# A loop that turns at another place, and reads of a scratch tensor that are cut and moved

## The chip, the core and the metric

The kernel runs on one core of a Trainium2 chip. The core has five engines that run their own instruction streams and meet at semaphores: TensorE (PE in the profile; PEld is its weight load), VectorE (DVE), ScalarE (ACT), GpSimd (POOL) and SyncE (SP), which here issues every DMA. Sixteen DMA engines move the data between the chip's memory (HBM) and the core's SBUF. The metric is the device time of one execution in microseconds (us).

## The reference

The input x has 16 images of 192 channels of 128 x 128 pixels. Two layers follow each other, each with a group normalization in front (32 groups of 6 channels, so the statistics of a whole image's group are needed before its pixels can be used) and a residual:

```python
x = x + depthwise_conv3x3(gn(x))     # one 3x3 kernel for all channels
x = x + layer1(gn(x))
# layer1: 1x1 conv 192 -> 48 channels ("mixed"), then
#   16 channels: 1x1 conv
#   16 channels: fractional Fourier transform, work on magnitude and phase, transform back
#   16 channels: real 2-D Fourier transform, work on magnitude and phase, transform back
#   1x1 conv 48 -> 192
```

Everything is float32.

## The kernel before

The images are worked on one after the other. An image lies in SBUF as `image` (rows of pixels on the partitions, channels and columns along them), except that the first 48 channels of x stand in `early`, a part of the big buffer `area`. For each image:

1. **Convolution.** ScalarE subtracts the mean of each group (`centre`, L736), TensorE convolves it by three banded matmuls for each half group (`conv`, L495 to L497), VectorE adds the result to x (L1059; this is y), and takes the statistics of y and, during the first groups of a quarter, those of the next quarter's x (L1011). At the fifth group of a quarter TensorE averages these statistics (`x_average`, L480, which waits for VectorE's aggregate L1017), at the sixth their variance (`x_variance`, L485). There are 32 groups. PSUM has room for three groups, so TensorE may run some groups ahead of VectorE.
2. **y through HBM.** SyncE stores each finished group to the HBM tensor `y_px` (L385). For the mixing y has to come back with the channels on the partitions. `y_in(b)` waits until the stores of a part are in and issues its reads: parts 0 and 1 are the channels 0 to 63 and 64 to 127, read into `wide` on partitions 0 to 63 and 64 to 127 (two DMAs each, one for each half of the pixels, "side"; L375). The last 64 channels, in three parts, go into `narrow`: side 0 on partitions 0 to 63, side 1 on 64 to 127 (L379). The bounds of the parts are in `Y_PARTS`:
```python
Y_PARTS = [(0, 64), (64, 128), (128, 156), (156, 186), (186, 192)]
```
A part is read two groups after its last one; the last two parts are read behind the last store.
3. **Mixing.** 16 steps of 2 x 512 pixels (`mix_step`; L528 for the 128 wide channels, L532 for the 64 narrow ones). Only the first 8 steps (`KEPT`) have been read so far. The others are read late by SyncE: `wide_late` (L404, 128 channels, 4 steps) and `narrow_late` (L409), in between its stores of the mixed channels x1 to HBM (`out_steps`, L398). Step 8 waits for `wide_3` and `narrow_3`, step 12 for `wide_4` and `narrow_4`. Narrow data of later steps take the place of the earlier ones, so `narrow_late` stands behind the first four mixed steps. ScalarE copies each step out of PSUM (L758).
4. **x1 back.** When all of x1 is stored, SyncE reads it with the image's rows on the partitions (L424), and the transforms begin with L557.
5. **Transforms and the last 1x1 convolution** (`final`, L718; VectorE adds it to `image`, L1240). A third of the image at a time is stored to `out` (L437), and the next image is loaded in its place (L442). In the last units TensorE also takes `x_average` and `x_variance` of the next image's first quarter, and VectorE its `x_rstd` (L1000 to L1004).

Each engine's program is a loop over the images. TensorE, VectorE and SyncE loop over 15 images (`Fori(0, N - 1)`) with a copy of the body for the last image behind the loop; ScalarE and GpSimd loop over 16. So TensorE and VectorE jump back 14 times and fall through once. TensorE's body is `one_image`, from `conv` to `final`. Nothing else orders the work: each engine runs its instructions as written, and each DMA waits only for what SyncE waits for before it.

Of the kernel before, what the change touches and what calls it, by code (L numbers as in the profile page):

```python
# [8 lines left out]
N, C, H, W = 16, 192, 128, 128  # L9
# [125 lines left out]
def build(nc, x, tables, once, at, l0_w, l0_b, w1, w1_t, ws, ws_b, wf_in, wf_b, ww_t, ww_b,  # L135
# [6 lines left out]
    with ctx:  # L142
# [3 lines left out]
        def sem(name):  # L146
            return ctx.enter_context(nc.semaphore(name))
# [12 lines left out]
        STEPS, PX = 16, 512  # L160
        KEPT = 8
        at_s1 = STEPS * 2 * PX
        wide = area[:, 0:at_s1].rearrange("p (i s x) -> p i s x", s=2, x=PX)
# [54 lines left out]
        y_px = nc.dram_tensor("y_px", [C, H * W], f32, kind="Internal").ap()  # L218
# [49 lines left out]
            "abs_sum", "abs_done", "t_turned", "t_turned_act", "t_turned_dve", "final", "final_out", "link")}  # L268
        loaded = [[sem(f"loaded{q}_{i}") for i in range(LOADS)] for q in range(Q)]
        stored = [[sem(f"stored{q}_{i}") for i in range(LOADS)] for q in range(Q)]  # L270
        Y_PARTS = [(0, 64), (64, 128), (128, 156), (156, 186), (186, 192)]
        Y_LAST = [(c1 + CG - 1) // CG - 1 for _, c1 in Y_PARTS]
        y_stored = [sem(f"y_stored{b}") for b in range(len(Y_PARTS))]
        CATS = [(c, c + 2) for c in range(C0, C1, 2)] + [(0, C0)]
# [10 lines left out]
        def group(g):  # L285
            return slice(g * CG, (g + 1) * CG)
# [63 lines left out]
        def _(sp):  # L350
# [16 lines left out]
            def y_out_and_in(n):  # L367
                def y_in(b):
                    c0, c1 = Y_PARTS[b]
                    groups = Y_LAST[b] - (Y_LAST[b - 1] if b else -1)  # L370
                    sp.wait_ge(y_stored[b], n * 16 * groups + 16 * groups)
                    if c1 <= 128:
                        src = y_px[c0:c1].rearrange("c (s i x) -> c s i x", s=2, x=PX)
                        for side in range(2):
                            sp.dma_start(wide[c0:c1, 0:KEPT, side, :], src[:, side, 0:KEPT, :]).then_inc(S["wide_in"], 16)  # L375
                    else:
                        for side in range(2):
                            at_px = side * STEPS * PX
                            sp.dma_start(area[64 * side + c0 - 128:64 * side + c1 - 128, at_s1:at_s1 + KEPT * PX],  # L379
                                         y_px[c0:c1, at_px:at_px + KEPT * PX]).then_inc(S["narrow_in"], 16)  # L380

                for g in range(G):
                    sp.wait_ge(S["y_out"], n * G + g + 1)
                    part = min(b for b in range(len(Y_PARTS)) if g <= Y_LAST[b])
                    sp.dma_start(y_px[group(g)].rearrange("c (h w) -> h c w", w=W), image[:, group(g), :]).then_inc(y_stored[part], 16)  # L385
                    for b in range(3):
                        if g == Y_LAST[b] + 2:
                            y_in(b)
                y_in(3)
                y_in(4)  # L390

            def x1_out_and_in(n):
                top = x1_px.rearrange("o (s i x) -> o s i x", s=2, x=PX)

                def out_steps(a, b):
                    sp.wait_ge(S["mixed_copied"], n * STEPS + b)
                    for side in range(2):
                        sp.dma_start(top[:, side, a:b, :], wide[64 * side:64 * side + C1, a:b, 0, :]).then_inc(S["x1_stored"], 16)  # L398

                def wide_late(k, name):  # L400
                    steps = slice(KEPT + 4 * k, KEPT + 4 * k + 4)
                    src = y_px[0:128].rearrange("c (s i x) -> c s i x", s=2, x=PX)
                    for side in range(2):
                        sp.dma_start(wide[:, steps, side, :], src[:, side, steps, :]).then_inc(S[name], 16)  # L404

                def narrow_late(k, name):
                    for side in range(2):
                        at_px = (side * STEPS + KEPT + 4 * k) * PX
                        sp.dma_start(area[64 * side:64 * side + 64, at_s1 + 4 * k * PX:at_s1 + 4 * (k + 1) * PX],  # L409
                                     y_px[128:C, at_px:at_px + 4 * PX]).then_inc(S[name], 16)  # L410

                wide_late(0, "wide_3")
                for a in range(0, STEPS - 2, 2):
                    out_steps(a, a + 2)
                    if a == 2:
                        narrow_late(0, "narrow_3")
                        wide_late(1, "wide_4")
                    if a == 6:
                        narrow_late(1, "narrow_4")
                out_steps(STEPS - 2, STEPS - 1)  # L420
                out_steps(STEPS - 1, STEPS)
                sp.wait_ge(S["x1_stored"], n * 288 + 288)
                for i, (c0, c1) in enumerate(CATS):
                    sp.dma_start(cat[:, c0:c1, :], x1_px[c0:c1].rearrange("c (h w) -> h c w", w=W)).then_inc(cat_in[i], 16)  # L424

            with sp.Fori(0, N - 1) as n:
# [5 lines left out]
                for third in range(3):  # L432
                    sp.wait_ge(S["final_out"], n * NF + READY[third])
                    done = [k for k, c in enumerate(ALL_PARTS) if third * C // 3 < c.stop <= (third + 1) * C // 3]
                    for k in done:
                        c = ALL_PARTS[k]
                        sp.dma_start(out_v[n, :, c, :], image[:, c, :]).then_inc(stored[k // LOADS][k % LOADS], 16)  # L437
                    for k in done:
                        if k >= LOADS:
                            c = ALL_PARTS[k]  # L440
# [14 lines left out]
        def _(pe):  # L455
# [27 lines left out]
            def x_variance(n, q):  # L483
                pe.wait_ge(S["x_dev"], n * Q + q + 1)
                mm(ps[:, 5, 0:GQ], tab("average"), dev[:, 0:GQ], start=True, stop=True)\  # L485
                    .then_inc(S["x_var"], 1)
# [13 lines left out]
            x_average(0, 0)  # L500
            x_variance(0, 0)

            def one_image(n, more):
                for q in range(Q):
                    for g in range(GQ):
                        conv(n, q * GQ + g)
# [32 lines left out]
                    mm(ps[rows, 1, 64:65], w1s[:, 0, :], col1[:, 1, 0:1], start=True, stop=False, skip_group_check=True)  # L539
                    last = mm(ps[rows, 1, 64:65], w1s[rows, 1, :], col1[rows, 1, 1:2], start=False, stop=True, skip_group_check=True)  # L540
                last.then_inc(S["mix_bias"], 1)
                pe.wait_ge(S["wide_in"], n * 64 + 64)
                pe.wait_ge(S["narrow_in"], n * 96 + 96)
                for i in range(STEPS):
                    mix_step(i)
                pe.wait_ge(S["mix_ready"], n + 1)


                def plane_1(u):
                    k, p = divmod(u, PAIRS)  # L550
                    if u >= 4:
                        pe.wait_ge(S["plane_1_out"], n * 2 * PAIRS + u - 3)
                    for i, (c0, c1) in enumerate(CATS):
                        if c0 == FIRST[k] + 2 * p:
                            pe.wait_ge(cat_in[i], n * 16 + 16)
                    for i in range(2):
                        last = mm(ps[:, PLANE_BANK[u % 4], i * 256:(i + 1) * 256], cat[:, FIRST[k] + 2 * p + i, :],  # L557
                                  tab("dft_h") if k else real_row("frft"), start=True, stop=True)
                    last.then_inc(S["plane_1"], 1)
# [149 lines left out]
                for u, (c, m, w, v) in enumerate(FINAL_UNITS):  # L709
# [13 lines left out]
                    if more and u == NF - 1:  # L723
                        x_variance(n + 1, 0)

            with pe.Fori(0, N - 1) as n:
                one_image(n, True)
            one_image(N - 1, False)

        @block.scalar  # L730
        def _(act):
# [550 lines left out]
```

## Time and profile before

| what | value |
|---|---|
| median of 3 runs | 6217.65 us (6212.98 to 6220.03) |
| the profiled execution | 6215.07 us; span from first to last instruction 6213.3 us |
| TensorE busy | 5450.0 us, 88% of the span |
| VectorE busy | 3562.7 us, 57% |
| ScalarE, GpSimd busy | 1850.8 us (30%), 782.2 us (13%) |
| data DMAs | 907.70 MB, 54.8% of the 16 DMA engines' time |

One execution is profiled. Its rows give the start and length of every instruction, the idle time of the engine ahead of it and what ended that idle time, as the semaphores show it. The granted clock of TensorE (PEclk) is given as a share of full speed. An image takes some 386 us, so one image can be read for all; what differs between the first, the inner and the last image is where the loops begin and end.

### The profile page before, as it was taken

To read this page: it belongs to the slowest core of one execution; us is meant where nothing else is said; L and a number is where in the kernel's file an instruction comes from. 1 tells how busy PE (TensorE), PEld (TensorE's weight loads), DVE (VectorE), ACT (ScalarE), POOL (GpSimd) and SP (SyncE) were. 2 spreads that over 40 slices of the span, in tenths; PEclk is the share of its full clock that TensorE was granted. 3 is DMA by queue.
4 is the path that set the end of the run, shared out by engine and by line. 5 is a ranking of instruction groups with operands and counts; after the bars stand their busy time and mean duration, and the time that the engine had idled before them with its cause. 6 is when DMAs were issued, how large, how long until landed. Compare 5 with 4: busy or idle time off the path is not lost.

```text
span 6213.3 us, 79619 instructions
## 1 busy us (share of the span) xinstructions
PE 5450.0 (88%) x27096; PEld 3963.5 (64%) x27096; DVE 3562.7 (57%) x6691; ACT 1850.8 (30%) x2864; POOL 782.2 (13%) x613
## 2 busy tenths in 40 slices
PE   7798897988979889798898988889888898898978
PEld 4484864848657486574855748557485674856747
DVE  6554575546745467464674646646466464564744
ACT  1321413214132241422414223142231422314232
POOL 0200302003020020200202002020020300203011
PEclk9899998999989999899998999989999899999989
DMA  7357193671936719366192761927628285282852
GB/s 189 106 155 205 27 249 97 166 200 28 246 93 177 189 38 241 88 189 178 47 240 81 198 169 53 237 78 204 163 71 231 66 219 147 81 226 61 229 138 82
DMA packets 1381345, 913.38 MB, mean 147 GB/s; under 512 B 30936, under 2 KB 1276200, under 8 KB 1374632
## 3 DMA queue, kind: packets, MB, share of 16 engines
q1 hardware_dynamic: 1380904, 907.70, 54.8%
q8 instruction: 252, 4.13, 0.3%
q14 instruction: 189, 1.55, 0.1%
HBM read 454.59 MB, written 452.98 MB: 146 GB/s over the span
## 4 chain that ended last, share of the span: by engine, by line
issue 87%; POOL 10%; PE 2%; POOLq 0%; DVE 0%; ACT 0%; DVEq 0%; ACTq 0%
POOL area L876 2%; POOL area L872 2%; POOL area L880 2%; POOL area L890 2%; POOL area L884 1%; POOL area L922 1%; PE ps L718 1%; PE ps L658 0%; PE ps L659 0%; PE ps L674 0%; PE ps L675 0%; PE ps L605 0%; PE ps L706 0%; PE ps L624 0%; POOLq L875 0%
## 5 line engine op out<-in xcount | busy, mean ns | idle before, releaser
L872 POOL TENSOR_TENSOR area<-area 128x512 f32<-128x512 f32 (+1 forms) x96 | 128.3, 1336 | 4542.9 <-ACT area L780 4542.9
L1106 DVE COPY area<-ps 128x512 f32<-128x512 f32 x128 | 125.5, 1019 | 992.9 <-PE ps L574 992.9
L718 PE MATMUL ps<-blk_o,area 98*128 98x128 f32 x6144 | 692.4, 275 | 0.0
L718 PEld LDWEIGHTS ps<-blk_o,area 98*128 98x128 f32 x6144 | 688.6, 192 | 0.0
L495 PE MATMUL ps<-image,band 128*128 128x384 f32 x1536 | 626.3, 489 | 0.0
L496 PE MATMUL ps<-image,band 128*128 128x381 f32 x1536 | 616.7, 483 | 0.0
L497 PE MATMUL ps<-image,band 128*128 128x381 f32 x1536 | 616.7, 483 | 0.0
L1059 DVE SCALAR_TENSOR_TENSOR image<-ps,rstd,image 128x768 f32<-128x768 f32 x384 | 388.1, 1011 | 357.2 <-PE ps L497 357.2
L1062 DVE BATCH_NORM_STATS2 yparts<-image 128x6 f32<-128x384 f32 x1024 | 522.4, 552 | 17.5
L1240 DVE TENSOR_TENSOR image<-image,ps 128x1024 f32<-128x1024 f32 x384 | 469.1, 1222 | 105.5 <-PE ps L718 82.7
L528 PE MATMUL ps<-area,w1s 128*64 128x512 f32 x1024 | 309.5, 686 | 164.4 <-DMA area<-y_px 164.3
L496 PEld LDWEIGHTS ps<-image,band 128*128 128x128 f32 x1536 | 291.8, 190 | 203.5
L497 PEld LDWEIGHTS ps<-image,band 128*128 128x128 f32 x1536 | 291.8, 190 | 199.7
L658 PE MATMUL ps<-table,area 128*65 128x256 f32 (+1 forms) x1024 | 337.7, 413 | 81.0 <-POOL area L890 75.9
L495 PEld LDWEIGHTS ps<-image,band 128*128 128x128 f32 x1536 | 287.0, 190 | 183.0
L557 PE MATMUL ps<-table,area 128*128 128x256 f32 x1024 | 310.5, 440 | 84.8 <-DMA area<-x_px 84.8
L758 ACT ACTIVATE area<-ps,bias 128x512 f32<-128x512 f32 x256 | 176.0, 687 | 639.3 <-PE ps L532 639.3
L1011 DVE BATCH_NORM_STATS2 parts<-image 128x6 f32<-128x384 f32 x768 | 365.3, 545 | 0.8 <-DMA image<-x 0.8
L736 ACT ACTIVATE image<-image,nmean 128x768 f32<-128x768 f32 x384 | 322.3, 921 | 126.3 <-DVE rstd L1004 126.3
L741 ACT ACTIVATE tiny<-ps,eps_t 128x8 f32<-128x8 f32 x64 | 17.1, 268 | 1060.5 <-PE ps L485 1060.3
L1114 DVE RECIPROCAL area<-area 128x512 f32<-128x512 f32 (+1 forms) x96 | 323.5, 3370 | 3.3
L659 PE MATMUL ps<-table,area 128*65 128x256 f32 (+1 forms) x1024 | 325.3, 401 | 0.0
(182 smaller groups left out, 8916.6 us busy)
## 6 DMA issues: line engine op xcount, KB each, us to landing
y_px<-image SPq DMA_DIRECT2D x512, 384.0 KB, 5.0
out<-image SPq DMA_DIRECT2D x256, 768.0 KB, 7.6
image<-x SPq DMA_DIRECT2D x192, 768.0 KB, 9.2
area<-y_px SPq DMA_DIRECT2D x128, 1024.0 KB, 11.8
area<-x SPq DMA_DIRECT2D x64, 768.0 KB, 8.4
x_px<-area SPq DMA_DIRECT2D x224, 192.0 KB, 2.8
area<-y_px SPq DMA_DIRECT2D x64, 512.0 KB, 9.8
area<-x_px SPq DMA_DIRECT2D x256, 128.0 KB, 2.5
```

The lines of the kernel that those rows point to most:

```text
L495: mm(o, band[:, 1, :], x, start=True, stop=False)
L496: mm(o[:, :, 1:W], band[:, 0, :], x[:, :, 0:W - 1], start=False, stop=False)
L497: last = mm(o[:, :, 0:W - 1], band[:, 2, :], x[:, :, 1:W], start=False, stop=True)
L658: mm(o, planes_of(k, 0)[:, 2 * p + i, :], real_row(name), start=True, stop=False)
L659: last = mm(o, planes_of(k, 1)[:, 2 * p + i, :], imag_row(name), start=False, stop=True)
L718: last = mm(o[:, :, :, i], turned[0:T, (2 * v + bank) * (w // 2) + i, :], blk_o[0:T, c:c + m, :], start=i == 0, stop=True, skip_group_chec ...
L736: nc.scalar.activation(x, x, ACT.Identity, bias=nmean0[:, g:g + 1]).then_inc(S["centred"], 1)
L1011: linked[2] = v.bn_stats(parts[:, g, 6 * j:6 * j + 6], x_of(c, c + 3))
L1059: v.scalar_tensor_tensor(y, o, rstd0[:, g:g + 1], xc, ALU.mult, ALU.add).then_inc(S["y_out"], 1)
L1062: last = v.bn_stats(yparts[:, i, 6 * j:6 * j + 6], image[:, g * CG + 3 * j:g * CG + 3 * j + 3, :])
L1114: v.reciprocal(lot(j, 3), lot(j, 3)).then_inc(S["inverse"], 1)
L1240: v.tensor_tensor(y, y, o, ALU.add).then_inc(S["final_out"], 1)
```

## The change

Three edits. First, TensorE's body is cut in two, `to_mixed` (convolution and mixing) and `to_out` (transforms and last convolution); the loop runs `to_out(n)` and `to_mixed(n + 1)`, with `to_mixed(0)` ahead of it and `to_out(N - 1)` behind it. The order of TensorE's work is the same. Second, the last 64 channels are read in four parts, with bounds at 174 and 186, and the third last part is read two groups behind its last one. Third, `y_in(0)` reads the first 64 channels for all 16 steps, in four DMAs instead of two; `wide_late` reads channels 64 to 127 alone, and SyncE waits for all narrow reads before the first of it.

```diff
-        Y_PARTS = [(0, 64), (64, 128), (128, 156), (156, 186), (186, 192)]
+        Y_PARTS = [(0, 64), (64, 128), (128, 156), (156, 174), (174, 186), (186, 192)]
...
                         for side in range(2):
-                            sp.dma_start(wide[c0:c1, 0:KEPT, side, :], src[:, side, 0:KEPT, :]).then_inc(S["wide_in"], 16)
+                            for i in ((0, KEPT) if b == 0 else (0,)):
+                                sp.dma_start(wide[c0:c1, i:i + KEPT, side, :], src[:, side, i:i + KEPT, :]).then_inc(S["wide_in"], 16)
...
-                    for b in range(3):
+                    for b in range(4):
                         if g == Y_LAST[b] + 2:
                             y_in(b)
-                y_in(3)
                 y_in(4)
+                y_in(5)
...
-                    src = y_px[0:128].rearrange("c (s i x) -> c s i x", s=2, x=PX)
+                    src = y_px[64:128].rearrange("c (s i x) -> c s i x", s=2, x=PX)
                     for side in range(2):
-                        sp.dma_start(wide[:, steps, side, :], src[:, side, steps, :]).then_inc(S[name], 16)
+                        sp.dma_start(wide[64:128, steps, side, :], src[:, side, steps, :]).then_inc(S[name], 16)
...
+                sp.wait_ge(S["narrow_in"], n * 128 + 128)
                 wide_late(0, "wide_3")
...
-            def one_image(n, more):
+            def to_mixed(n):
...
-                pe.wait_ge(S["wide_in"], n * 64 + 64)
-                pe.wait_ge(S["narrow_in"], n * 96 + 96)
+                pe.wait_ge(S["wide_in"], n * 96 + 96)
+                pe.wait_ge(S["narrow_in"], n * 128 + 128)
                 for i in range(STEPS):
                     mix_step(i)
                 pe.wait_ge(S["mix_ready"], n + 1)
 
+            def to_out(n, more):
...
+            to_mixed(0)
             with pe.Fori(0, N - 1) as n:
-                one_image(n, True)
-            one_image(N - 1, False)
+                to_out(n, True)
+                to_mixed(n + 1)
+            to_out(N - 1, False)
```

TensorE's program before, around the end of its loop. L718 is the last convolution, L485 the variance for the next image, L726 the loop, L495 the convolution (here in the copy for the last image); an ISA row is a wait.

```order
L718 MATMUL ps<-blk_o,area 128x128 x8
L484 ISA
L485 MATMUL ps<-dev,table 128x8
L726 REGISTER_ALU
L726 COMPARE_AND_BRANCH
L495 MATMUL ps<-area,band 128x384
L496 MATMUL ps<-area,band 128x3x127
L497 MATMUL ps<-area,band 128x3x127
```

The same place after the change; the convolution is L497 to L499 here, the variance L487.

```order
L721 MATMUL ps<-blk_o,area 128x128 x8
L486 ISA
L487 MATMUL ps<-dev,table 128x8
L491 ISA
L497 MATMUL ps<-area,band 128x384
L498 MATMUL ps<-area,band 128x3x127
L499 MATMUL ps<-area,band 128x3x127
```

The branch is gone from between the variance and the convolution. It now stands behind the last mixing step (L530 and L534; L560 is the first matmul of the transforms, before L557):

```order
L522 ISA
L530 MATMUL ps<-area,w1s 64x512 x2
L534 MATMUL ps<-area,w1s 64x512 x2
L548 REGISTER_ALU
L730 REGISTER_ALU
L730 COMPARE_AND_BRANCH
L560 MATMUL ps<-table,area 128x256 x6
```

SyncE's program before, from the store of the second last group to the first late read. `area` is the buffer that holds `wide` and `narrow`; the first number of a shape is the count of channels.

```order
L385 DMA y_px<-image 128x6x128
L383 ISA
L385 DMA y_px<-image 128x6x128
L371 ISA
L379 DMA area<-y_px 30x4096 x2
L371 ISA
L379 DMA area<-y_px 6x4096 x2
L404 DMA area<-y_px 128x4x512 x2
```

And after the change, from the same store on:

```order
L386 DMA y_px<-image 128x6x128
L371 ISA
L380 DMA area<-y_px 18x4096 x2
L384 ISA
L386 DMA y_px<-image 128x6x128
L371 ISA
L380 DMA area<-y_px 12x4096 x2
L371 ISA
L380 DMA area<-y_px 6x4096 x2
L413 ISA
L405 DMA area<-y_px 64x4x512 x2
```

A read of 18 channels now stands ahead of the last store, two of 12 and of 6 behind it, and a wait (L413) ahead of the late read of 64 channels.

## Rows read from the trace of the kernel before

**Rows 1.** List of waits: engine, line, releaser: us in total, times, longest.
```profile
PE ps L528 <- DMA area<-y_px: 164.3, 47, 6.2
PE ps L557 <- DMA area<-x_px: 84.8, 16, 5.4
PE ps L495 <- ACT area L736: 78.1, 16, 7.2
ACT L736 <- issue: 76.8, 15, 6.1
```

**Rows 2.** Timeline, start of second image: start, length, instruction, count, [idle before, releaser].
```profile
419.83 0.94 ACT L736 ACTIVATE area<-area,nmean 128x768 f32<-128x768 f32 x1 [36.12 <-DVE dev L1027]
419.85 0.39 PE L485 MATMUL ps<-dev,table 128*128 128x8 f32 x2
...
423.22 0.17 DVE L1004 TENSOR_TENSOR rstd<-rstd,newt 128x8 f32<-128x8 f32 x1
...
425.76 1.64 PE L495 MATMUL ps<-area,band 128*128 128x384 f32 x2 [5.52 <-ACT area L736]
...
432.24 1.02 DVE L1059 SCALAR_TENSOR_TENSOR image<-ps,rstd,area 128x768 f32<-128x768 f32 x1 [8.85 <-PE ps L497]
...
445.78 0.59 DVE L1017 BATCH_NORM_AGGREGATE xmv<-parts 128x2 f32<-128x12 f32 x7
...
447.33 0.28 PE L480 MATMUL ps<-xmv,table 128*128 128x8 f32 x2
...
555.20 0.41 PE L513 MATMUL ps<-ymv,table 128*128 128x32 f32 x2 [2.41 <-DVE ymv L1074]
```

**Rows 3.** Timeline, start of the last image, behind the loop.
```profile
5815.67 0.39 PE L485 MATMUL ps<-dev,table 128*128 128x8 f32 x2
...
5816.64 0.91 PE L495 MATMUL ps<-area,band 128*128 128x384 f32 x2 [0.58 <-ACT area L736]
...
5825.57 0.56 DVE L1011 BATCH_NORM_STATS2 parts<-image 128x6 f32<-128x384 f32 x1 [0.80 <-DMA image<-x]
...
5943.90 0.41 PE L513 MATMUL ps<-ymv,table 128*128 128x32 f32 x2 [2.41 <-DVE ymv L1074]
```

**Rows 4.** Timeline, TensorE, start of the first image.
```profile
41.62 1.65 PE L495 MATMUL ps<-area,band 128*128 128x384 f32 x2 [0.37 <-ACT area L736]
```

**Rows 5.** Timeline, ScalarE, behind its last jump back.
```profile
5775.83 1.28 ACT L736 ACT_TABLE_LOAD   x1 [3.66 <-issue]
```

**Rows 6.** Timeline, SyncE, end of the second image's convolution.
```profile
550.02 0.36 SPq L385 DMA_DIRECT2D y_px<-image  x1
...
553.87 0.36 SPq L385 DMA_DIRECT2D y_px<-image  x1
554.37 3.39 SPq L379 DMA_DIRECT2D area<-y_px  x4
```

**Rows 7.** Timeline, TensorE, second image's mixing steps 0, 8 and 12.
```profile
566.93 1.97 PE L528 MATMUL ps<-area,w1s 128*64 128x512 f32 x4 [5.87 <-DMA area<-y_px]
...
587.49 1.97 PE L528 MATMUL ps<-area,w1s 128*64 128x512 f32 x4 [2.81 <-DMA area<-y_px]
...
598.91 1.08 PE L528 MATMUL ps<-area,w1s 128*64 128x512 f32 x4 [1.77 <-DMA area<-y_px]
```

**Rows 8.** Stretches: engines' busy us (count), PEclk, DMA share, GB/s (last).
```profile
488.00:496.00 8.00, 8.00 (x26) 4.75 (x25) 5.21 (x17) 4.59 (x6) 0.00 (x0) 1.00 1.07 214
503.00:523.00 20.00, 20.00 (x66) 12.04 (x65) 16.56 (x50) 6.15 (x9) 0.00 (x0) 1.00 0.34 99
555.00:561.00 6.00, 2.16 (x12) 1.84 (x12) 2.97 (x16) 0.29 (x1) 0.00 (x0) 0.63 1.04 241
561.00:566.00 5.00, 0.06 (x1) 0.00 (x0) 1.48 (x4) 0.00 (x0) 0.00 (x0) 0.50 0.97 104
567.00:570.00 3.00, 3.00 (x8) 0.52 (x8) 0.00 (x0) 0.00 (x0) 0.00 (x0) 0.50 1.04 384
```

**Rows 9.** DMA issues from 542 to 543, then 546 to 547: KB each, us to landing.
```profile
y_px<-image SPq DMA_DIRECT2D x1, 384.0 KB, 5.1
...
y_px<-image SPq DMA_DIRECT2D x1, 384.0 KB, 2.7
```

## The prediction

> **What bounds the kernel now.** TensorE is the busy engine, so what counts is where it stands still. I read the list of waits first, then the timeline of one image of sixteen (the second, 420 to 805 us), then the DMA rate in stretches of it. The list names three places that the edits touch [rows 1]: 164.3 us in front of L528 (the mixing of channels) for reads of y, 84.8 us in front of L557 (the first matmul behind the mixing) for x1, and 78.1 us in front of L495 (the first convolution of an image) "for ScalarE".
>
> The third is put down to the wrong cause. In the second image ScalarE's centring ended at 420.77, TensorE's last matmul at 420.24, and the convolution began at 425.76 [rows 2]. The last image begins in the copy of the code behind the loop, without a jump back, and there the same wait is 0.58 us [rows 3]; in the first it is 0.37 [rows 4]. So (78.1 - 0.58 - 0.37) / 14 = 5.5 us per image is TensorE's jump back to the head of its loop. ScalarE's own jump shows alike: 76.8 us over 15, up to 6.1, in which it waited for nothing that the profile shows [rows 1]; its shortest is 3.66 [rows 5]. The Trainium skill (Runtime: NRT & Kernel Launch, Instruction fetch mechanics) has a reason: instructions are prefetched in sequence, and a taken branch out of the window fetches its target anew. By that rule VectorE's long loop pays as TensorE's does, so that the edit wins less than TensorE's own jump; no row shows VectorE's.
>
> Behind the pause the first pair of matmuls takes 1.64 us [rows 2], without it 0.91 [rows 3]: the granted clock has fallen to its lower level. From the last matmul of the old image (L485) to the first on the finished convolution (L513) it is 419.85 to 555.20 = 135.35 us with the jump [rows 2] and 5815.67 to 5943.90 = 128.23 without [rows 3]: 7.1 us per jump.
>
> **The turn moved to the trip.** The jump now stands between the last mixing step and L557, where TensorE waits for x1 anyway: 84.8 / 16 = 5.3 us [rows 1]. A jump of 5.5 beside a wait of 5.3 leaves 0.2 to 0.3 uncovered, 14 x 0.25 = 3.5 us. If that cover were gone a jump would cost its 5.5.
>
> In front of the convolution not all of the 7.1 us is won, since VectorE jumps back there too, and that edit leaves it. VectorE's last instruction of the old image ends at 423.39; its first of the new one starts at 432.24, when the convolution is there [rows 2], so its jump may cost anything from nothing to 8.85 us without being seen. I take ScalarE's mean, 76.8 / 15 = 5.1 [rows 1], the nearest row. Then VectorE starts at 428.5. From there its chain through three groups to the aggregate that TensorE waits for (L480) takes what it took before, 432.24 to 446.37 = 14.1 us [rows 2], so the aggregate is there at 442.6. TensorE comes there from the centring: 420.8 + 0.1, then five groups of 3.85 (the last two stores of y are issued at 550.02 and 553.87 [rows 6], one per group), 440.2; it waits 2.4 us. L480 stands at 442.7 instead of 447.33 [rows 2]: 4.6 us won, and 14 x 4.6 = 64.4. With a jump of 6.1 it is 3.6 each, with 3.7 it is 6.0, with nothing the full 7.1, with 8.85 some 0.9. What is late next is VectorE, not the loads of x: the one wait for x in the run is 0.80 us, in the last image, 9.9 us behind L485 [rows 3], and in the others VectorE starts later than there.
>
> **The last reads of y.** Before, 30 channels (two DMAs of 480 KB) were issued at 554.37 and six (two of 96 KB) before 557.76, and TensorE went on at 566.93 [rows 6, 7]. From 555 to 561 the DMA engines moved 241 GB/s (the last store and the 30 channels), but from 561 to 566, while the six were under way and 2 MB of late reads stood behind them, only 104 GB/s at a full busy share; from 567 it was 384 [rows 8]. Six channels took 5 us, as long as thirty. So a piece costs about 4.8 us whatever its size, and pieces queue. The reason is in the rows of wider reads: y into 64 partitions came at 214 GB/s, into 128 at 384 [rows 8]; the fewer partitions, the slower.
>
> The Trainium skill (SBUF — State Buffer, Door 1: The DMA port swizzle) says that bandwidth follows how many of 16 ports the partitions reach, 64 reaching eight, about 218 GB/s. Our 214 agrees. Six channels a side reach two ports, four of the six rows one port: 64 KB at its 27.2 GB/s, 2.4 us a side and 4.8 for both, an estimate from that page, by which cutting a piece finer wins nothing; the 5 us of the row agree.
>
> Now there are three pieces, of 18, 12 and 6. The first goes out behind the store of 550.02, at 550.4 [rows 6]. With 1.6 us from issue to start, 1.2 for the last store, which gets between, and three pieces of 4.6 (18 and 12 are lighter than 30) it ends at 550.4 + 1.6 + 1.2 + 13.8 = 567.0; TensorE started 0.9 behind the end (566 to 566.93), so 567.9 to 568.5 against 566.93. I take +1.3 us per image. If a piece goes by bytes (197 KB at 214 GB/s, 0.9 us) and only the late reads slowed it, TensorE goes on at 557.8 + 1.6 + 0.9 + 0.9 = 561.2, just behind its matmuls on the weights, which end at 566.93 - 5.87 = 561.06 [rows 7]: -5.7. Upwards: another piece's 5 plus the 1.5 to 2.4 that the last store is delayed behind the first piece (a store behind the 28 channels took 5.1 to land, the next 2.7) [rows 9], +6.5.
>
> **The added wait on SyncE** (for all narrow reads) holds the first late read until about 568. Behind it stand that read, needed at mixing step 8, and the store of x1, due only when two mixing steps are done. It costs nothing: the read is 1 MB, 4.9 us at 214 GB/s, at some 576, while step 8 was reached at 587.49 - 2.81 = 584.7 [rows 7]. Without that cover it would be up to its 4.9.
>
> **The late reads halved.** Half the bytes, but half the partitions: 2.1 MB at 384 GB/s is 5.4 us, 1.05 MB at 214 is 4.9. So the waits of 2.81 us at step 8 and 1.77 at step 12 [rows 7] keep most of their size. The narrow read of step 8 stands ahead of the wide one in the queue and gains only what that took from it. Together I take -0.5; bounds 0 and -6 (both waits and the half clock behind the first).
>
> **64 channels for all sixteen steps** adds 2 MB to the convolution: 2.1 MB at 214 GB/s is 9.8 us. Behind the first read the DMA engines stand idle 66% of 503 to 523, 13.2 us [rows 8], and nothing but the next read waits for these stores. I cost it at nothing. With the convolution 4.6 us earlier the slack is about 0; what spills over has a second gap before 550, where a store landed in 2.7 us [rows 9]. If it spilled past that, each microsecond would be 16 us.
>
> **Sum**, against the profiled execution (6215.07 us, span 6213.3): -64.4 + 3.5 + 16 x (1.3 - 0.5) = -48.1, so 6167.0. The median of the runs is 2.6 higher than that execution; with it the forecast is 6169.
>
> **Rivals.**
> The late reads were the brake: the narrow ones land at once when nothing follows them. For it: 2 MB were queued right behind, and the rate rose when the narrow ones were in. Against: with nothing but stores behind, 28 channels also held a store back by 2.4 us [rows 9]. Then step 0 gains 5.7 and the rest 0.5: 6215.1 - 64.4 + 3.5 - 16 x 6.2 = 6055; half of it, 6105.
>
> VectorE's jump is short: the full 7.1 is won, 6215.1 - 99.4 + 3.5 + 12.8 = 6132. For it: no row shows that jump, and ScalarE's shortest is 3.66 [rows 5]. Against: ScalarE and TensorE pay over 5 on the mean.
>
> Slower: the three pieces queue at the end of the convolution. With +6.5 at step 0 it is 6215.1 - 64.4 + 3.5 + 16 x 6.0 = 6250. It decides from (64.4 - 3.5) / 16 = 3.8 us net per image. For it: the six channels' 5 us; against: the first piece starts 4 us earlier than anything did.
>
> The move does not do what it says: the new jump begins only when x1 has landed, or its code comes slower beside those loads. Then 14 x 5.3 = 74 come back, about 6238. Against: ScalarE's jump of the same length ran beside nothing that waited.
>
> **How the numbers follow.** Forecast 0.66, brake by late reads 0.13, short jump of VectorE 0.12, queued pieces 0.06, uncovered jump 0.03. The forecast's own range is 6120 to 6203 (jump of VectorE 3.7 to 6.1, step 0 from -1 to +2.5). The range 6085 to 6204 adds the short jump and half of the brake; left out are the two slow cases and the rest. Faster by over 0.2% (12 us, what a measurement here can tell) 0.87: the first three but for a tail of the forecast; within it 0.07; slower 0.06.
>
> **What would show it.** Right: L495 starts 0.6 us behind L485 in every image, without the slow pair, L480 waits 2 to 3 us for VectorE's aggregate in the first quarter of 14 images, L557's wait is about 5.5, L528's sum near 164 + 16 x 0.8 = 177. Wrong: L528's sum under 100 (the brake), L480 without a wait (short jump), L557 waiting 8 or more, or L528 over 230. A DMA queue that is still full when the second wide read of the convolution is issued would break the cover.

## The result, and the profile after

The changed kernel takes 6114.51 us (median of 6107.48 to 6122.23) where the kernel before takes 6218.56; the ratio is 0.9835 with a 95% interval of 0.9818 to 0.9852. The forecast was 6169 us: 104 us were won, where the sum had 48.

The profiled execution has a span of 6105.7 us, against 6213.3. Its list of waits (engine, line, releaser: us in total, times, longest) answers to [rows 1]; the edits shift each line by two to five.

```profile
PE ps L530 <- DMA area<-y_px: 115.4, 47, 3.8
PE ps L560 <- DMA area<-x_px: 94.1, 16, 7.1
...
DVE image L1064 <- issue: 39.4, 7, 7.3
...
PE ps L482 <- DVE xmv L1022: 32.1, 28, 14.2
...
PE ps L497 <- DVE image L1064: 19.5, 14, 3.0
...
PE ps L497 <- ACT area L741: 9.1, 16, 0.6
```

The first convolution's 78.1 us for ScalarE are 9.1. VectorE's own jump, which no row of before showed, stands there as 39.4 us over 7 images, 5.6 each, and TensorE waits for VectorE at L482 and L497. Half of the 32.1 us at L482 is older, and its longest wait of 14.2 us stands ahead of the first image; the list of the kernel before has it too:

```profile
PE ps L480 <- DVE xmv L1017: 16.6, 16, 14.2
```

The mixing's wait for y fell from 164.3 to 115.4 us; 177 had been forecast.

The timeline of the second image, TensorE, answers to [rows 2] and [rows 7] (start, length, instruction, count, [idle before, releaser]).

```profile
417.14 0.39 PE L487 MATMUL ps<-dev,table 128*128 128x8 f32 x2
418.11 0.91 PE L497 MATMUL ps<-area,band 128*128 128x384 f32 x2 [0.58 <-ACT area L741]
...
426.93 0.91 PE L497 MATMUL ps<-area,band 128*128 128x384 f32 x2 [0.85 <-DVE image L1064]
...
440.03 0.39 PE L482 MATMUL ps<-xmv,table 128*128 128x8 f32 x2 [1.29 <-DVE xmv L1022]
...
548.00 0.41 PE L515 MATMUL ps<-ymv,table 128*128 128x32 f32 x2 [2.41 <-DVE ymv L1079]
...
557.21 1.98 PE L530 MATMUL ps<-area,w1s 128*64 128x512 f32 x4 [3.48 <-DMA area<-y_px]
...
577.49 1.68 PE L530 MATMUL ps<-area,w1s 128*64 128x512 f32 x4 [2.39 <-DMA area<-y_px]
...
588.31 1.08 PE L530 MATMUL ps<-area,w1s 128*64 128x512 f32 x4 [1.10 <-DMA area<-y_px]
...
602.11 3.26 PE L560 MATMUL ps<-table,area 128*128 128x256 f32 x7 [5.67 <-DMA area<-x_px]
```

The first pair of the convolution takes 0.91 us, not 1.64. From L487 to L515 it is 548.00 - 417.14 = 130.86 us (forecast 130.75, before 135.35). From L515 to mixing step 0 it is 9.21 us, before 566.93 - 555.20 = 11.73.

Adding up such rows over all images, between the same waits, shows where the time went (us over the run, in the two profiled executions; the first row has the 15 images behind the first, the last row takes the last image only up to TensorE's next wait for VectorE):

| from, to | before | after | change | forecast |
|---|---|---|---|---|
| last matmul of the old image to the matmul on the finished convolution (L513, after: L515) | 2020.3 | 1963.4 | -56.9 | -64.4 |
| from there to mixing step 0 | 188.2 | 147.6 | -40.6 | +20.8 |
| mixing step 0 to the wait for x1 | 647.7 | 638.7 | -9.0 | -8.0 |
| wait for x1 (L557, after: L560) | 84.8 | 94.1 | +9.3 | +3.5 |
| from there to the next image | 2939.8 | 2930.0 | -9.8 | 0 |

One row carries the miss: step 0 was to come 1.3 us later per image, and it came 2.5 us earlier.

SyncE's queue at the end of the second image's convolution answers to [rows 6]:

```profile
543.32 1.10 SPq L380 DMA_DIRECT2D area<-y_px  x2
546.67 0.38 SPq L386 DMA_DIRECT2D y_px<-image  x1
547.19 5.58 SPq L380 DMA_DIRECT2D area<-y_px  x4
557.18 1.24 SPq L405 DMA_DIRECT2D area<-y_px  x2
```

The 18 channels go out at 543.32, ahead of the last store (546.67); the 12 and the six behind it; the first late read only at 557.18, when all narrow ones are in. The stretches show it (engines' busy us and counts, then PEclk, DMA share, GB/s):

```profile
549.00:553.00 4.00, 0.95 (x6) 0.83 (x6) 2.34 (x11) 0.29 (x1) 0.00 (x0) 0.69 0.61 166
553.00:556.00 3.00, 0.73 (x6) 0.61 (x5) 1.48 (x4) 0.00 (x0) 0.00 (x0) 0.50 0.27 66
556.00:557.20 1.20, 0.00 (x0) 0.00 (x0) 0.00 (x0) 0.00 (x0) 0.00 (x0) 0.50 0.00 0
```

No transfer of a narrow read starts behind 556 (the view counts each where it starts), and TensorE goes on 1.2 us later. While the six channels came in, the DMA engines were busy 27% of the time, against 97% in [rows 8], where 2 MB of late reads stood behind them.

### The profile page after: what moved, and what is told of

Its sections match the earlier page's. It is cut to its first block, busy times and chain, and to the rows that moved or that the text cites. A ratio compares the mean times of both kernels' runs of the same rounds, so it can differ in the third digit from the quotient of the medians.

```text
span 6105.7 us, 79712 instructions
## 1 busy us (share of the span) xinstructions
PE 5406.3 (89%) x27096; PEld 3934.1 (64%) x27096; DVE 3561.4 (58%) x6691; ACT 1848.4 (30%) x2864; POOL 782.1 (13%) x613
## 4 chain that ended last, share of the span: by engine, by line
issue 87%; POOL 10%; PE 2%; POOLq 0%; DVE 0%; ACT 0%; DVEq 0%; ACTq 0%
POOL area L881 2%; POOL area L877 2%; POOL area L885 2%; POOL area L895 2%; POOL area L889 1%; POOL area L927 1%; PE ps L721 1%; PE ps L661 0%; PE ps L662 0%; PE ps L677 0%; PE ps L678 0%; PE ps L608 0%; PE ps L709 0%; PE ps L627 0%; POOLq L880 0%
## 5 line engine op out<-in xcount | busy, mean ns | idle before, releaser
L497 PE MATMUL ps<-image,band 128*128 128x384 f32 x1536 | 626.5, 490 | 0.0
L499 PE MATMUL ps<-image,band 128*128 128x381 f32 x1536 | 616.9, 483 | 0.0
L1067 DVE BATCH_NORM_STATS2 yparts<-image 128x6 f32<-128x384 f32 x1024 | 522.4, 552 | 17.5
L499 PEld LDWEIGHTS ps<-image,band 128*128 128x128 f32 x1536 | 292.2, 190 | 199.3
L530 PE MATMUL ps<-area,w1s 128*64 128x512 f32 x1024 | 307.8, 682 | 116.2 <-DMA area<-y_px 115.4
L497 PEld LDWEIGHTS ps<-image,band 128*128 128x128 f32 x1536 | 287.3, 190 | 182.7
L560 PE MATMUL ps<-table,area 128*128 128x256 f32 x1024 | 300.5, 428 | 94.1 <-DMA area<-x_px 94.1
```

The costliest lines, as they stand in the source:

```text
L497: mm(o, band[:, 1, :], x, start=True, stop=False)
L499: last = mm(o[:, :, 0:W - 1], band[:, 2, :], x[:, :, 1:W], start=False, stop=True)
L1067: last = v.bn_stats(yparts[:, i, 6 * j:6 * j + 6], image[:, g * CG + 3 * j:g * CG + 3 * j + 3, :])
```

## The experiments

The theories on step 0. **Brake**: the late wide reads queued behind the six channels slow them, and SyncE's wait takes that away. **Hand-over**: the finer pieces leave less behind the last store. **Halving**: the late reads have half the bytes. Against all three stands the prediction's theory of pieces, 4.6 to 4.8 us each and queued. The table has what each kernel measured; "step 0" is the mean from the matmul on the finished convolution to mixing step 0, "mixing" from there to the wait for x1 (us per image), "image start" and "behind x1" are the first and last rows of the table above (us per run). Each ratio is against runs of the kernel before beside it, whose medians were 6216.6 to 6219.0 us.

| kernel | median us | ratio to before, 95% | image start | step 0 | mixing | behind x1 |
|---|---|---|---|---|---|---|
| before | 6218.6 | | 2020.3 | 11.76 | 40.5 | 2939.8 |
| after | 6114.5 | 0.9835 [0.9818, 0.9852] | 1963.4 | 9.23 | 39.9 | 2930.0 |
| turn alone | 6169.8 | 0.9921 [0.9905, 0.9938] | 1959.6 | 11.82 | 41.0 | 2937.7 |
| wait alone | 6177.5 | 0.9937 [0.9920, 0.9954] | 2015.5 | 10.13 | 41.1 | 2919.3 |
| finer alone | 6186.3 | 0.9952 [0.9935, 0.9969] | 2016.7 | 10.74 | 40.7 | 2924.5 |
| sixteen alone | 6190.0 | 0.9950 [0.9933, 0.9967] | 2016.5 | 12.22 | 40.8 | 2917.8 |
| after, no wait | 6143.8 | 0.9881 [0.9864, 0.9897] | 1962.4 | 11.57 | 39.9 | 2933.0 |
| after, no sixteen | 6127.2 | 0.9858 [0.9842, 0.9874] | 1958.7 | 9.43 | 41.1 | 2932.2 |
| after, pieces moved | 6125.9 | 0.9849 [0.9833, 0.9866] | 1963.8 | 9.68 | 40.5 | 2936.5 |
| before, both turns | 6123.2 | 0.9848 [0.9832, 0.9864] | 1917.0 | 11.78 | 40.6 | 2937.7 |
| after, both turns | 6073.7 | 0.9774 [0.9758, 0.9790] | 1917.0 | 9.25 | 39.6 | 2938.4 |
| and late reads first | 6062.2 | 0.9747 [0.9731, 0.9763] | 1917.0 | 9.33 | 39.6 | 2937.0 |

**The turn alone.** The kernel before, with TensorE's loop cut as in the change:

```diff
-            with pe.Fori(0, N - 1) as n:
-                one_image(n, True)
-            one_image(N - 1, False)
+            to_mixed(0)
+            with pe.Fori(0, N - 1) as n:
+                to_out(n, True)
+                to_mixed(n + 1)
+            to_out(N - 1, False)
```

> Only TensorE's loop is turned; the reads of y are as before. All theories agree on what this part does: 4.5 us per image from the last matmul of one image to the first on the finished convolution (135.35 to 130.86 in the second image of the changed kernel), less 0.6 us at the first matmul behind the mixing (5.3 to 5.9), so 14 x 4.5 - 14 x 0.6 = 55 us, about 6163. The mixing should show the 164 us of before. If the whole gain of 104 us comes from here, the reads of y did nothing; if the mixing gains too, the convolution that starts at full clock hands the reads over earlier.

It won 49 us. In its profiled execution the image start gained 60.7 us, and 11 came back at the wait for x1 (5.3 to 6.0 per image), 8 in the mixing. Step 0 did not move (11.82), so the gain at step 0 in the changed kernel belongs to the reads. No edit stands in the mixing here, and still it took 0.5 us more per image (41.0 against 40.5): differences of that size there say little on an edit.

**The wait alone.**

```diff
+                sp.wait_ge(S["narrow_in"], n * 96 + 96)
                 wide_late(0, "wide_3")
```

> Only SyncE's wait for all narrow reads is put ahead of the first late wide read. Brake theory (2 MB of late reads behind the six channels slow them): the first mixing step waits 2.5 to 5.7 us less, 16 x that is 40 to 91 us, 6127 to 6178, and the DMA rate from 561 to 566 no longer stands at 104 GB/s. Piece theory of the prediction (a piece costs 4.8 us whatever stands behind it): no change at the first step, 6217, or a few us slower where the late read now comes late for mixing step 8 (its wait 2.8 us grows).

Step 0 came 1.6 us earlier per image, below the range, but far from the nothing of the piece theory. SyncE's queue, then the stretches behind it (columns as above), second image:

```profile
552.81 3.33 SPq L379 DMA_DIRECT2D area<-y_px  x4
563.71 0.93 SPq L404 DMA_DIRECT2D area<-y_px  x2
```

```profile
553.00:558.00 5.00, 0.82 (x4) 0.59 (x4) 3.32 (x17) 0.29 (x1) 0.00 (x0) 0.71 0.99 247
558.00:561.00 3.00, 1.27 (x8) 1.14 (x8) 1.53 (x5) 0.00 (x0) 0.00 (x0) 0.50 0.58 115
561.00:563.70 2.70, 0.00 (x0) 0.00 (x0) 0.00 (x0) 0.00 (x0) 0.00 (x0) 0.50 0.05 6
```

The same 30 and six channels as before, with nothing behind them: from the first issue at 552.81 to TensorE's start at 563.73 it is 10.9 us, in the kernel before 566.93 - 554.37 = 12.6. So 1.6 of the 5 us that the prediction read as the price of six channels were the late reads. The transfers of all narrow channels are in the trace, and over all images they split this: the last one ends 9.1 us behind the matmul on the finished convolution where it ended 10.2 before, and TensorE goes on 1.0 us behind that end instead of 1.5. Of the run's 41 us this is 26; 20 more came behind x1 (see the sixteen steps), and the mixing gave some back.

**The finer pieces alone.**

```diff
-        Y_PARTS = [(0, 64), (64, 128), (128, 156), (156, 186), (186, 192)]
+        Y_PARTS = [(0, 64), (64, 128), (128, 156), (156, 174), (174, 186), (186, 192)]
...
-                    for b in range(3):
+                    for b in range(4):
...
-                y_in(3)
                 y_in(4)
+                y_in(5)
```

> Only the last reads of y are cut into 18, 12 and 6 channels instead of 30 and 6; the late wide reads stay right behind them. Piece theory: 1.3 us more per image, about 6238. Brake theory: the six channels still have the 2 MB behind them, so the first step gains nothing or little, 6217 within 15. Theory that the earlier hand-over alone gives the gain (18 channels leave the queue before the last store, so that only 12 and 6 are left behind it): 2.5 us per image, about 6178.

Step 0 came 1.0 us earlier though the late reads still stood right behind the six channels. Hand-over is a second cause, at less than half of its expected 2.5. Second image, SyncE's issue of the 18 channels and TensorE's step 0:

```profile
549.35 1.10 SPq L379 DMA_DIRECT2D area<-y_px  x2
565.33 1.12 PE L528 MATMUL ps<-area,w1s 128*64 128x512 f32 x2 [5.58 <-DMA area<-y_px]
```

Some 15 of the 32 us that this run won stand behind x1 and not here.

**The sixteen steps alone.** The 64 channels are read for all sixteen steps and the late reads halved:

```diff
-                            sp.dma_start(wide[c0:c1, 0:KEPT, side, :], src[:, side, 0:KEPT, :]).then_inc(S["wide_in"], 16)
+                            for i in ((0, KEPT) if b == 0 else (0,)):
+                                sp.dma_start(wide[c0:c1, i:i + KEPT, side, :], src[:, side, i:i + KEPT, :]).then_inc(S["wide_in"], 16)
...
-                    src = y_px[0:128].rearrange("c (s i x) -> c s i x", s=2, x=PX)
+                    src = y_px[64:128].rearrange("c (s i x) -> c s i x", s=2, x=PX)
```

> Only the 64 channels are read for all sixteen steps in the convolution, and the late wide reads are halved (1 MB instead of 2 MB each), with no wait on SyncE. Brake theory: half the bytes stand behind the six channels, so the first step gains about half, 1.2 to 2.8 us per image, with 0.4 and 0.7 us at mixing steps 8 and 12: 6160 to 6180. Piece theory: the first step as before, only the 1.1 us of steps 8 and 12: about 6200. If the added 2 MB in the convolution spill over: slower, with a wait for y at the first step above 6 us.

Its time lies between the two expected ones, but for another reason: step 0 came 0.5 us *later*, and the mixing gained nothing on the mean (step 12, which waited up to 1.8 us before, waits 0.8 to 1.4 in seven images, but 2.6 to 3.1 in eight). Half the bytes on half the partitions are no smaller brake. The 2 MB added to the convolution are not what came in the way: in the second image the 30 channels are issued 0.83 us ahead of the matmul on the finished convolution (551.78 and 552.61), as in the kernel before (554.37 and 555.20), and over all images the last narrow transfer ends 10.2 us behind that matmul, as before. TensorE goes on 2.0 us behind that end instead of 1.5, which is the whole 0.5; what holds it there no row shows. In its profiled execution (span 6198.0, the slowest of its four) the whole gain lies behind the wait for x1. The stretches there, first of the kernel before, then of this one:

```profile
612.40:614.40 2.00, 1.98 (x5) 1.61 (x6) 0.00 (x0) 0.00 (x0) 0.00 (x0) 0.50 0.87 240
614.40:616.40 2.00, 2.00 (x6) 1.56 (x5) 0.00 (x0) 0.75 (x2) 0.00 (x0) 0.50 0.90 262
616.40:618.40 2.00, 2.00 (x7) 1.64 (x6) 0.00 (x0) 0.88 (x2) 0.00 (x0) 0.60 0.55 152
618.40:620.40 2.00, 2.00 (x11) 1.77 (x10) 0.62 (x1) 0.13 (x1) 0.00 (x0) 1.00 0.85 248
```

```profile
609.10:611.10 2.00, 1.99 (x5) 1.63 (x6) 0.00 (x0) 0.00 (x0) 0.00 (x0) 0.50 0.86 248
611.10:613.10 2.00, 2.00 (x9) 1.69 (x8) 0.00 (x0) 1.07 (x2) 0.00 (x0) 0.74 0.61 174
613.10:615.10 2.00, 2.00 (x11) 1.77 (x10) 0.00 (x0) 0.69 (x2) 0.00 (x0) 1.00 0.86 246
```

In the second image, after the same wait of some 5 us, both run at the lower clock (PEclk 0.50, which is 1.2 GHz). In this kernel the stretch from 613.10, 4 us behind the wait, is at 2.4 GHz throughout, in the other only the one from 618.40, 6 us behind it. No edit touches this place. Both cases occur in every kernel: the stretch from this wait to the next one for VectorE takes 48.0 to 49.7 us over all images of all kernels, the shorter where the clock is back sooner. It takes less than 49 in 3 of the 16 images of the kernel before, in 9 of the changed one and in 15 here. No row shows what decides it. "Behind x1" is 22 us shorter here than before; 15.3 of them lie in these stretches (787.7 us over the run before, 772.4 here), and where the rest lies stays open. So a kernel's total says less on an edit than the stage in which the edit stands.

**Everything but the wait.**

```diff
-                sp.wait_ge(S["narrow_in"], n * 128 + 128)
                 wide_late(0, "wide_3")
```

> The changed kernel without SyncE's wait for the narrow reads. So far the first mixing step comes this long behind the matmul on the finished convolution, a mean over 16 images: 11.76 us before, 11.82 with the turn alone, 10.13 with the wait alone, 10.74 with the finer pieces alone, 12.22 with the sixteen steps alone, 9.23 with all. If the parts add, taking the wait away gives 11.2, 1.6 to 2.0 us more per image, so 6114 + 16 x 1.8 = 6143 (6135 to 6150). If the finer pieces had done it, 9.3 and 6115.

Step 0 falls back to 11.57 us: without the wait nearly all of the 2.5 us are gone. So the wait gives 2.3 us per image beside the other edits and 1.6 alone. The finer pieces and the sixteen steps together give 0.2 without it, where alone the one gave 1.0 and the other took 0.5; how much the finer pieces give beside the wait no run shows by itself.

**Everything but the sixteen steps.**

```diff
-                            for i in ((0, KEPT) if b == 0 else (0,)):
-                                sp.dma_start(wide[c0:c1, i:i + KEPT, side, :], src[:, side, i:i + KEPT, :]).then_inc(S["wide_in"], 16)
+                            sp.dma_start(wide[c0:c1, 0:KEPT, side, :], src[:, side, 0:KEPT, :]).then_inc(S["wide_in"], 16)
```

with the late reads of 128 channels again.

> The changed kernel without the 64 channels read for all sixteen steps: the late wide reads carry 128 partitions again. If the parts add, the first mixing step comes at 9.1 us as with it, and the waits at steps 8 and 12 grow by the 0.4 and 0.7 us that the edit gave: 16 x 1.0 more, about 6130. Rival: the edit's added 2 MB in the convolution and its 64-partition late reads cost as much as they give (alone it moved the first step from 11.76 to 12.22), then 6114 within 8. And the granted clock behind the wait for x1 may fall otherwise: in the kernel before the stretch from there to the next wait took 49.2 us per image, in the one with the sixteen steps alone 48.4, which is worth 13 us by itself.

13 us slower than the changed kernel, near the 16 expected, though the two intervals overlap. In the profiled execution the mixing takes 1.2 us more per image (its waits at steps 8 and 12), step 0 0.2 us more. Beside the other edits this one pays in the mixing, which alone it did not; why, no run shows.

**The pieces moved.** The cuts set so that no read lies between the last two stores:

```diff
-        Y_PARTS = [(0, 64), (64, 128), (128, 156), (156, 174), (174, 186), (186, 192)]
+        Y_PARTS = [(0, 64), (64, 128), (128, 150), (150, 168), (168, 186), (186, 192)]
```

> The changed kernel with the pieces of y cut at 150, 168 and 186 instead of 156, 174 and 186, so that no read is issued between the last two stores: 18 channels go out right behind the last store and six behind its landing. In the changed kernel the last store took 4.9 us to land, behind the 18 channels, and the last six were issued for it. If a read ahead delays the store, the store lands in about 3 us, the six come in at about 554 instead of 556.4 and the first step gains 2 us or more per image: 6075 to 6090. By the piece theory of the prediction (4.8 us each, queued) 18 and then six end at 546.7 + 1.6 + 9.6 = 557.9, 1.5 us later than now: 6130.

The gain did not come, and the time is near the 6130 us of the piece theory. SyncE's queue in the second image:

```profile
544.43 4.23 SPq L386 DMA_DIRECT2D y_px<-image  x2
549.27 2.87 SPq L380 DMA_DIRECT2D area<-y_px  x4
559.26 1.24 SPq L405 DMA_DIRECT2D area<-y_px  x2
```

All four reads were issued by 552.14, 3.5 us behind the last store (548.66), where the changed kernel needed 5.7 (547.05 to 552.77): the store did land sooner. But the six then queued behind the 18, and the narrow reads were all in 7.1 us after the last issue, against 4.4. Pieces do queue: two of them, one behind the other, took 559.26 - 549.27 = 10.0 us from issue to notice. It fits both kernels that what is left behind the last store decides, and 12 and six are less than 18 and six; 10.0 us less the prediction's 1.6 for the start are at most 4.2 for each of the two.

**VectorE's loop turned as well.**

```diff
+            MIXED_LINKS = dve_to_mixed(0)
             with dve.Fori(0, N - 1) as n:
-                one_image(n, True)
...
-            one_image(N - 1, False)
+                dve_to_out(n, True)
...
+                dve_to_mixed(n + 1)
+            dve_to_out(N - 1, False)
```

> The changed kernel with VectorE's loop turned at the same trip as TensorE's. VectorE's jump now stands in front of the first copy of the softmax stage, where VectorE waits 53 us for TensorE. If VectorE's jump is what kept 2.6 us of the 7.1 (130.86 us against 128.23 in the image that has no jump), the aggregate at L482 is no longer waited for and 14 x 2.6 = 36 us go: 6078. If something else sets it (ScalarE's own jump, the loads of x), 6114, with a new wait at the second convolution.

41 us faster than the changed kernel. The timeline of the second image, first TensorE's start, then VectorE's, then VectorE where its jump now stands:

```profile
417.33 0.91 PE L497 MATMUL ps<-area,band 128*128 128x384 f32 x2 [0.58 <-ACT area L741]
...
421.61 1.02 DVE L1064 SCALAR_TENSOR_TENSOR image<-ps,rstd,area 128x768 f32<-128x768 f32 x1 [1.71 <-PE ps L499]
...
606.59 1.03 DVE L1115 COPY area<-ps 128x512 f32<-128x512 f32 x1 [54.71 <-PE ps L577]
```

VectorE takes up the convolution at 421.61, 4.3 us behind TensorE's start; in the changed kernel it was 425.86, 7.8 us behind it, with 5.18 us of its own issue ahead. The image start takes 1917.0 us, the same in all three kernels with both turns.

**Both turns alone**, on the kernel before:

> The kernel before with TensorE's and VectorE's loop turned at the trip, the reads of y as they were. If VectorE's jump is all that kept the turn from its 7.1 us per image, every image takes 127.2 us from the first matmul of its convolution to the one on the finished convolution (as the last image does before) and the turn is worth 14 x 7.1 - 14 x 0.6 = 91 us: 6126. If the parts add, it stands as far above the changed kernel with both turns (6073.7) as the turn alone (6169.8) above the changed kernel (6114.5), 55 us: 6129. If the turns' gains overlap with those of the reads, less than 50 us above it.

6123.2 us: the turns are worth 94 us by themselves, and the reads' edits the remaining 49 (6123.2 to 6073.7). Beside TensorE's turn alone the reads' edits were worth 55 (6169.8 to 6114.5). By the expectation 55 meant that the gains add and less than 50 that they overlap; each median is known to some 10 us, so the two cannot be told apart.

**The late reads ahead of the stores of x1**, on the kernel with both turns:

```diff
-                    out_steps(a, a + 2)
+                    if a in (2, 6):
+                        sp.wait_ge(S["mixed_copied"], n * STEPS + a + 2)
                     if a == 2:
                         narrow_late(0, "narrow_3")
                         wide_late(1, "wide_4")
                     if a == 6:
                         narrow_late(1, "narrow_4")
+                    out_steps(a, a + 2)
```

> The changed kernel with both loops turned, and the late reads for mixing steps 8 and 12 are issued ahead of the stores of x1 that wait for the same step, not behind them. In the changed kernel the narrow read for step 8 was issued at 568.6, 4.9 us after the first store of x1, and step 8 waited 2.4 us. If the read's place in the queue sets that wait, 1 to 2.4 us of it and up to 1.1 at step 12 go, 16 to 50 us: 6025 to 6058. If the transfer itself sets it (1 MB wide read behind the narrow one), nothing: 6074. Against it: the stores of x1 then come later, and the reads of x1 behind the mixing with them; should the wait for x1 grow by as much, 6074 too.

6062.2 us, 11 less than without it, with intervals that still touch; it is the fastest measured. The waits for y stay (110.6 us against 114.0): they move from step 8 to step 12. Second image, steps 8 and 12, first with both turns, then with the late reads first as well:

```profile
573.77 1.98 PE L530 MATMUL ps<-area,w1s 128*64 128x512 f32 x4 [2.46 <-DMA area<-y_px]
584.85 1.08 PE L530 MATMUL ps<-area,w1s 128*64 128x512 f32 x4 [1.33 <-DMA area<-y_px]
```

```profile
574.19 1.08 PE L532 MATMUL ps<-area,w1s 128*64 128x512 f32 x4 [0.21 <-DMA area<-y_px]
585.38 1.97 PE L532 MATMUL ps<-area,w1s 128*64 128x512 f32 x4 [3.06 <-DMA area<-y_px]
```

On the mean over all images step 8 waits 0.3 us instead of 2.7, and step 12 waits 3.0 instead of 1.1. Where the 11 us come from stays open: the two profiled executions differ by only 2.9.

## Why the prediction was right or wrong

- **TensorE's jump is 5.5 us and not ScalarE: right.** It left the start of the image at once (0.58 us in every image).
- **VectorE's jump becomes the bound: right, its size a little under.** Taken were 5.1 us, the rows show 5.6 (39.4 over 7), and 56.9 us were won where 64.4 stood. With both turns the start takes no more than in the image without jumps. The wait did not stand at L480 (now L482) alone, as forecast with 2 to 3 us: TensorE waits 1.3 us there in most images, and 0.6 to 3.0 earlier, at L497 (19.5 us over 14). The rule of the Trainium skill (Runtime: NRT & Kernel Launch, Instruction fetch mechanics), that a taken branch out of the window has to fetch its target, fits in that both engines pay, 5.6 and 5.5; that the fetch fills this time no run here shows.
- **The jump hides behind the wait for x1: nearly.** 9.3 us stay over 14 jumps (94.1 against 84.8), 0.7 each and not 0.25.
- **"So a piece costs about 4.8 us whatever its size, and pieces queue": the step that failed,** in its first half. The 5 us of the six channels in [rows 8] were read as their price, though the prediction had seen the 2 MB behind them. Alone, SyncE's wait took 1.6 us off. In the second image of the changed kernel step 0 came 557.21 - 543.32 = 13.9 us behind the first issue, where the sum had 1.6 + 1.2 + 13.8 + 0.9 = 17.5: 3.6 of the 3.8 us of the miss are in this. If its other three terms hold, the three pieces took 10.2 us and not 13.8, 3.4 each and not 4.6. Part of that is not the late reads: with the finer pieces alone, and the late reads still behind them, it was 565.33 - 549.35 = 16.0. The rival of the late reads as the brake, half of it, stood at 6105 us. That the measured time lies near it is in part luck: step 0's 2.5 us per image are near its half of 5.7, but the finer pieces have a share in them, and 9.8 us came from behind x1, where nothing was forecast. The full size of that rival (a piece going by its bytes) was as wrong: the six channels are 0.2 MB and came at 66 GB/s.
- The estimate of 4.8 us from the Trainium skill (SBUF — State Buffer, Door 1: The DMA port swizzle) put the two sides one behind the other, 2.4 us each. The six channels' transfer, some 3 us (the stretch from 553 to 556), lies between one side and both, so the estimate was too high, and its agreement with the 5 us of the row, which had the late reads behind it, was chance.
- **SyncE's wait costs nothing: so in the changed kernel** (the mixing takes 39.9 us with it and without); alone the mixing grew by 0.6, as it did by 0.5 with the turn alone, which touches nothing there. But the wait was costed as if it could only lose, and it was the larger part of the gain at step 0: 1.6 us alone against 1.0 for the finer pieces.
- **Halved late reads, -0.5 per image:** the mixing as a whole took 0.6 us less, of which the edit itself gave 1.2 (41.1 without it) and the other edits took half.
- **64 channels for sixteen steps cost nothing in the convolution: right,** or nearly. Alone the image start takes 2016.5 us against 2020.3; in the changed kernel 1963.4 with the edit and 1958.7 without, 0.3 per image at most. At step 0 it costs 0.5 alone, which the prediction did not have, and nothing beside the other edits (9.23 with it, 9.43 without).
- **Behind x1: not foreseen.** -9.8 us at a place that no edit touches, where the granted clock returns sooner in some images than in others.
- **The ranges.** The time lies below the forecast's own range (6120 to 6203) and within the wider one (6085 to 6204) by the half of the brake that was added to it. By its own terms the first should begin lower: with a jump of 3.7 and step 0 at -1 the sum is 6215.1 - 84.0 + 3.5 - 24.0 + 2.6 = 6113.

## What to carry to other kernels

A DMA's time read from a trace can hold what stood in the queue behind it, here 1.6 us: before it is taken as a price, look for the same transfer with nothing behind it, or leave the bound open at that end. A SyncE wait that holds back bulk reads until the short ones are in can pay where the bulk has slack. Where two engines jump back at the same place, the gain of moving one is limited by the other's jump; move both to where each waits anyway. A kernel's total can move by some 20 us of 6200 at a place that no edit touches, so an edit is read from its stage.

## What the runs showed of the hardware

- A loop's jump back costs TensorE 5.5 us and VectorE 5.6 with these bodies, and disappears beside a wait of 54.7 us; beside a wait of 5.3 us 0.7 to 0.8 stays (9.3 and 11.0 us over 14 jumps).
- Two wide reads of 1 MB each queued behind the reads of six channels delay the step that needs these by 1.6 us: their last transfer ends 1.1 us later, and TensorE goes on 0.5 us later behind that end. Halving their bytes by halving their partitions did not help (step 0 at 12.22 us instead of 11.76).
- After the same wait of some 5 us the granted clock was at 2.4 GHz throughout from 4 us on in one image and from 6 us on in another, with no edit at that place; the stretch behind the wait takes 48.0 to 49.7 us by it, and the stage differs by up to 22 us per run between kernels.
